# Wo split in row blocks beside the QKV projection, and ten attention batches beside output-projection tiles

## The edit

- The order of the buffers changes: Wo's raw, `hi` and `lo` parts are eight row blocks each. Five raw blocks lie where nothing of the QKV stage is used once the last chunk's x has been split, and three where a QKV weight slot becomes free.
- Five raw blocks of Wo and the o columns of tile 0 are loaded in the third iteration of chunk 3, the other three before its last iteration. In the last iteration ScalarE and VectorE split o of tile 0 and four blocks; the other four are split in step 0. The bias bo is loaded in chunk 0.
- Step t holds batch 22 + t and output tile t, for ten steps; no batch runs without a tile. Six output tiles, in place of eight, are left to `later_programs`, whose x loads, stores, `load_xt` and `split_xt` are put in another order.
- Behind the QKV projection the queue loads o of tile 1, two x tiles and the first half of q, k and v, and the second half behind o of tile 3. The store of chunk 2's o goes from step 1 to step 2.

```diff
...
 TAIL = QKV_ITERS - LAG
+EARLY = ATT_BATCHES - TAIL
+BASE = EARLY * P
...
+LATE = (OUT_TILES - EARLY) // 2
...
     with ExitStack() as stage2:
-        sb(stage2, "wo_hi", [P, KT, HID], F32R)
-        with ExitStack() as unsplit:
-
-            sb(unsplit, "wo_raw", [P, KT, HID])
-        sb(stage2, "wo_lo", [P, KT, HID], F32R)
+        for k in range(4):
...
-            sb(stage2, f"x_tok{u}", [P, HID])
...
+        for s in range(SLOTS):
+            sb(stage2, f"wo_lo{4 + s}", [P, HID], F32R)
+            sb(stage2, f"wo_hi{2 * s}", [P, HID], F32R)
+            sb(stage2, f"wo_hi{2 * s + 1}", [P, HID], F32R)
+        sb(stage2, "wo_lo7", [P, HID], F32R)
+    with ExitStack() as unsplit:
+
+        for k in range(4):
+            sb(unsplit, f"wo_raw{k}", [P, HID])
+        sb(unsplit, "beside_unsplit", [P, 8, HID])
+        for s in range(SLOTS):
+            sb(unsplit, f"wo_raw{4 + s}", [P, HID])
+            sb(unsplit, f"beside_unsplit{s}", [P, 2, HID])
+        sb(unsplit, "wo_raw7", [P, HID])
...
-        loop(eng, 0, FT // 2 - 1, pair)
-        pair(FT // 2 - 1, last=True)
+        loop(eng, 0, EARLY // 2 - 1, pair)
+        pair(EARLY // 2 - 1, last=True)
...
+        def load_wo(k):
+            sp.dma_start(wo_raw[k][:], w_o[k]).then_inc(wo_in[k], 16)
+
         for chunk in range(CHUNKS):
             first = chunk * ITERS
+            last = chunk == CHUNKS - 1
             if chunk == 0:
                 loop(sp, first, ITERS - 2, lambda it: iteration(chunk, it, (it + 2 - first) * SLOTS))
+                sp.dma_start(bo[:], b_o.partition_broadcast(P)).then_inc(bo_in, 16)
...
                 if chunk > 1:
                     store_o(chunk - 2)
+                if last:
+
+                    sp.wait_ge(x_ready, KT * CHUNKS)
+                    for k in (0, 1, 2, 3, 7):
+                        load_wo(k)
+
+                    sp.wait_ge(o_stored, 64)
+                    sp.dma_start(o_lo[0][:].bitcast(F32), o_dram[:, 0:P].rearrange("(k p) t -> p k t", p=P)
+                                 ).then_inc(o_in[0], 16)
                 loop(sp, first + 2, ITERS - 4, lambda it: iteration(chunk, it, (it + 2 - first) * SLOTS))
...
-            for n in range(2):
-                iteration(chunk, first + ITERS - 2 + n, None if last else n * SLOTS)
+            iteration(chunk, first + ITERS - 2, None if last else 0)
+            if last:
+                for s in range(SLOTS):
+
+                    sp.wait_ge(w_ready[s], QKV_ITERS)
+                    load_wo(4 + s)
+            iteration(chunk, first + ITERS - 1, None if last else SLOTS)
         for s in range(SLOTS):
 
             sp.wait_ge(tile_done[s], QKV_ITERS)
-            sp.wait_ge(w_ready[s], QKV_ITERS)
 
         def load_o(t, u):
             cols = at(sp, t * P)
@@ -381,17 +414,12 @@
             sp.dma_start(o_raw[u], o_dram[:, bass.ds(cols, P)].rearrange("(k p) t -> p k t", p=P)
                          ).then_inc(o_in[u], 16)
 
-        load_o(0, 0)
-        for k in range(KT):
-            sp.dma_start(wo_raw[:, k, :], w_o[k]).then_inc(wo_in[k], 16)
-        load_half(CHUNKS - 1, 0)
         load_o(1, 1)
-        sp.dma_start(bo[:], b_o.partition_broadcast(P)).then_inc(bo_in, 16)
         for u in range(2):
             sp.dma_start(x_tok[u][:], x[u * P:(u + 1) * P, :]).then_inc(x_tok_in[u], 16)
-        load_half(CHUNKS - 1, 1)
-
-        def finish_tile(t, u, more):
+        load_half(CHUNKS - 1, 0)
+
+        def finish_tile(t, u, more, behind_o=None):
             row = at(sp, t * P)
...
             if more:
                 load_o(t + 2, u)
+            if behind_o:
+                behind_o()
...
         finish_tile(0, 0, True)
-
-        store_o(CHUNKS - 2)
-        finish_tile(1, 1, True)
-        loop(sp, 1, FT // 2 - 2, pair)
+        finish_tile(1, 1, True, lambda: load_half(CHUNKS - 1, 1))
+
+        finish_tile(2, 0, True, lambda: store_o(CHUNKS - 2))
+        finish_tile(3, 1, True)
+
+        sp.wait_ge(o_stored, 64 * (CHUNKS - 1))
+        loop(sp, 2, EARLY // 2 - 3, pair)
 
         sp.wait_ge(q_packed, ATT_BATCHES)
-        sp.wait_ge(o_stored, 64 * (CHUNKS - 1))
         for u in range(2):
             start["load_o"](sp, u)
         for u in range(2):
-            finish_tile(FT - 2 + u, u, False)
-
-            sp.wait_ge(x1t_stored[u], 16 * FT // 2)
+            finish_tile(EARLY - 2 + u, u, False)
+
+            sp.wait_ge(x1t_stored[u], 16 * EARLY // 2)
             start["load_x"](sp, u)
-            start["load_next_o"](sp, 0, u)
         store_o(CHUNKS - 1)
...
+        before_tail = CHUNKS - 2
+        for chunk in range(CHUNKS - 1):
+            for half in range(2):
+                tail_begins = chunk == before_tail and half == 1
+                loop(pool, half * BATCHES // 2, BATCHES // 2 - int(tail_begins), lambda i: pack(chunk, i, half))
+        pack(before_tail, BATCHES - 1, 1, between=lambda: add_bias(0, 0))
+
         for half in range(2):
             def pair(i):
-                for u in range(2):
-
-                    pack(CHUNKS - 1, i * 2 + u, half, between=lambda: add_bias(i * 2 + u, u))
+                for v in range(2):
+
+                    pack(CHUNKS - 1, i * 2 + v, half, between=lambda: add_bias(i * 2 + v + 1, 1 - v))
             loop(pool, half * BATCHES // 4, BATCHES // 4, pair)
+        add_bias(EARLY - 1, 1)
...
+        def split_wo(k):
+
+            act.wait_ge(wo_in[k], 16)
+            nc.scalar.copy(wo_hi[k][:], wo_raw[k][:]).then_inc(wo_hi_ready, 1)
+
+        def split_o(t, u):
+
+            act.wait_ge(o_in[u], (t - u) * 8 + 16)
+            if not isinstance(t, int) or t > 1:
+
+                act.wait_ge(proj_done, t - 1)
+            if isinstance(t, int) and t == 1:
+                for s in range(SLOTS):
+                    act.wait_ge(tile_stored[s], 16 * QKV_ITERS)
+            src = o_lo[0][:].bitcast(F32) if isinstance(t, int) and t == 0 else o_raw[u]
+            nc.scalar.copy(o_hi[u][:], src).then_inc(o_hi_ready, 1)
+
+        def iteration(chunk, it, split, att, before, o_used, x_changes=False, wo=False):
...
+                if wo and s == SLOTS - 1:
+
+                    split_o(0, 0)
+                    for k in range(4):
+                        split_wo(k)
...
+        act.wait_ge(eps_set, 1)
+
+        def step(t, u, last):
+            b = t + TAIL
+            first = isinstance(t, int) and t == 0
+            if first:
+                split_wo(4)
             exponentials(b)
-            if next_k:
+            if first:
+                for k in range(5, KT):
+                    split_wo(k)
+            if not last:
                 place_k(b + 1)
-
-        batch(TAIL)
-        copy_o(TAIL - 1)
-        copy_probs(TAIL)
-        copy_rows(TAIL)
-        split_o(0, 0)
-        for k in range(KT):
-            split_wo(k)
-        act.wait_ge(eps_set, 1)
-
-        def step(t, u, last):
-            b = t + (TAIL + 1)
-            batch(b)
-            if not last:
                 split_o(t + 1, 1 - u)
             copy_o(b - 1)
-            if not isinstance(t, int) or t > 0:
+            if not first:
                 take_x1t(t - 1, 1 - u)
             copy_probs(b)
             if last:
@@ -610,14 +651,9 @@
             act.wait_ge(norm_step, t * NORM_STEPS + 5)
             nc.scalar.activation(root[:], moments[:, 1:2], ACT.Sqrt, bias=eps[:]).then_inc(root_ready, 1)
         tail(act, step)
-        b = ATT_BATCHES - 1
-        batch(b, next_k=False)
         start["split_hi"](act, 1)
-        copy_o(b - 1)
-        take_x1t(FT - 1, 1)
-        copy_probs(b)
-        copy_rows(b)
-        copy_o(b)
+        copy_o(ATT_BATCHES - 1)
+        take_x1t(EARLY - 1, 1)
...
-        def softmax(b):
...
+            if beside_exp:
+                beside_exp()
...
+            if before_v:
+                before_v()
             place_v(b)
...
+            src = o_lo[0][:].bitcast(F32) if isinstance(t, int) and t == 0 else o_raw[u]
+            nc.vector.tensor_tensor(o_lo[u][:], src, o_hi[u][:].bitcast(F32),
...
+        def split_wo(ks):
+            for k in ks:
...
+        split_wo(range(4))
 
         def step(t, u, last):
-            softmax(t + (TAIL + 1))
+            if isinstance(t, int) and t == 0:
+                softmax(TAIL, lambda: split_wo((4,)), lambda: split_wo(range(5, KT)))
+            else:
+                softmax(t + TAIL)
             if last:
                 start["split_lo"](dve, 0)
             else:
                 split_o(t + 1, 1 - u)
             norm(t, u)
         tail(dve, step)
-        softmax(ATT_BATCHES - 1)
...
-        scores(TAIL, TAIL * SOFTMAX_STEPS)
-        turn_o(TAIL - 1)
-        turn_probs(TAIL)
-        probs_by_v(TAIL)
-        for s in range(SLOTS):
-
-            pe.wait_ge(tile_staged[s], QKV_ITERS)
...
-            b = t + (TAIL + 1)
+            b = t + TAIL
             first = isinstance(t, int) and t == 0
             scores(b, b * SOFTMAX_STEPS)
+            if first:
```

(176 more changed lines are left out.)

## The computation

```python
def _L0_attn_ref(x, Wq, bq, Wk, bk, Wv, bv, Wo, bo):
    q = (x @ Wq.T + bq).reshape(B, S, H, D)       # B=2, S=1024, hidden 1024, H=32, D=32
    k = (x @ Wk.T + bk).reshape(B, S, H, D)
    v = (x @ Wv.T + bv).reshape(B, S, H, D)
    scores = jnp.einsum('bshd,bsgd->bshg', q, k) * inv_sqrt_d     # between the heads of one token
    scores = jnp.where(scores > THRESH, scores, -jnp.inf)
    attn = jax.nn.softmax(scores, axis=-1)
    out = jnp.einsum('bshg,bsgd->bshd', attn, v).reshape(B, S, Hd)
    return out @ Wo.T + bo

x = _layernorm(x + _L0_attn_ref(...))
x = _layernorm(x + _L0_ffn_ref(x, w_gate, w_up, w_down))          # gate and up: 1024 to 2752, down: back to 1024
```

## The kernel as it stood

| | before |
|---|---|
| measured time, median of 3 (lowest to highest) | 2144.82 us (2142.4 to 2147.32) |
| span of the profiled execution | 2140.4 us |
| PE busy | 2083.0 us, 97% |
| DVE busy | 1019.3 us, 48% |
| ACT busy | 790.8 us, 37% |
| POOL busy | 128.5 us, 6% |
| DMA | 249.95 MB, mean 117 GB/s |

### Its profile

How to read it: one execution, slowest core, us unless ns; L and a number is a source line. 1 busy time by engine, 2 the same in 40 slices (tenths; PEclk the granted TensorE clock), 3 DMA queues, 4 the chain that set the end, 5 groups by cost and what they waited for, 6 DMA issues and landing times.

```text
span 2140.4 us, 28600 instructions
## 1 busy us (share of the span) xinstructions
PE 2083.0 (97%) x11136; PEld 1711.9 (80%) x11136; DVE 1019.3 (48%) x1247; ACT 790.8 (37%) x876; POOL 128.5 (6%) x86
## 2 busy tenths in 40 slices
PE   8999999999968999999999999999999999999997
PEld 7878888888857878888888888887788888888885
DVE  3234564565456757343434344466434343434546
ACT  3236666666556743222222222222322222222222
POOL 0001111111112222000000000000000000000000
PEclk9999999999989999999999999999999999999998
DMA  6468569468376367211111112513311111113222
GB/s 203 142 195 235 161 171 232 157 182 212 103 218 181 139 199 249 92 49 49 49 49 49 49 49 82 168 68 113 111 49 49 49 49 49 49 49 133 82 68 92
DMA packets 199880, 249.95 MB, mean 117 GB/s; under 512 B 107280, under 2 KB 156560, under 8 KB 196368
## 3 DMA queue, kind: packets, MB, share of 16 engines
q1 hardware_dynamic: 199824, 249.18, 38.2%
HBM read 190.43 MB, written 58.72 MB: 116 GB/s over the span
## 4 chain that ended last, share of the span: by engine, by line
PE 95%; DVE 3%; issue 1%; ACT 1%; DMA 0%; ACTq 0%; POOL 0%; DVEq 0%; POOLq 0%
PE bank L1616 43%; PE tile_ps L737 25%; PE bank L1638 13%; PE bank L1025 4%; PE proj_ps L821 3%; PE bank L1651 2%; PE pv_ps L768 2%; PE scores_ps L749 1%; PE probs_ps L758 1%; PE o_ps L776 1%; DVE wo_lo L717 0%; DVE x_lo L626 0%; PE bank L1592 0%; PE bank L1669 0%; PE turn_ps L832 0%
## 5 line engine op out<-in xcount | busy, mean ns | idle before, releaser
L1616 PE MATMUL bank<-xt_hi,slot_hi 128*128 128x512 f32 x1376 | 424.1, 389 | 1.3 <-DVE slot_lo L1347 0.7
L1616 PE MATMUL bank<-xt_lo,slot_hi 128*128 128x512 f32 x1376 | 423.7, 389 | 0.0
L1616 PE MATMUL bank<-xt_hi,slot_lo 128*128 128x512 f32 x1376 | 423.6, 389 | 0.0
L1347 DVE TENSOR_TENSOR slot_lo<-raw,slot_hi 128x1024 fp32r<-128x1024 f32 (+2 forms) x124 | 162.3, 1309 | 377.8 <-ACT slot_hi L1189 234.0
L737 PE MATMUL tile_ps<-x_hi,w_hi 128*128 128x512 f32 x768 | 307.2, 400 | 9.4 <-DVE x_lo L626 9.2
L1616 PEld LDWEIGHTS bank<-xt_hi,slot_hi 128*128 128x128 f32 x1376 | 257.9, 188 | 55.3 <-issue 1.1
L1616 PEld LDWEIGHTS bank<-xt_hi,slot_lo 128*128 128x128 f32 x1376 | 258.3, 188 | 53.7
L1616 PEld LDWEIGHTS bank<-xt_lo,slot_hi 128*128 128x128 f32 x1376 | 258.3, 188 | 53.7
L737 PE MATMUL tile_ps<-x_hi,w_lo 128*128 128x512 f32 x768 | 300.6, 391 | 0.0
L737 PE MATMUL tile_ps<-x_lo,w_hi 128*128 128x512 f32 x768 | 299.9, 390 | 0.0
L631 DVE TENSOR_TENSOR w_lo<-w_raw,w_hi 128x1024 fp32r<-128x1024 f32 x96 | 122.7, 1278 | 278.6 <-ACT w_hi L488 278.4
(11 more groups left out here) (122 smaller groups left out, 2161.5 us busy)
## 6 DMA issues: line engine op xcount, KB each, us to landing
w_raw<-in_w_qkv SPq DMA_DIRECT2D x96, 512.0 KB, 3.4
raw<-in_w_gu SPq DMA_DIRECT2D x86, 512.0 KB, 3.3
qkv_scratch<-stage SPq DMA_DIRECT2D x96, 256.0 KB, 2.8
raw<-in_w_d SPq DMA_DIRECT2D x32, 704.0 KB, 4.1
q_in<-qkv_scratch SPq DMA_DIRECT2D x32, 256.0 KB, 6.5
k_in<-qkv_scratch SPq DMA_DIRECT2D x32, 256.0 KB, 9.3
v_in<-qkv_scratch SPq DMA_DIRECT2D x32, 256.0 KB, 12.2
o_scratch<-o_out SPq DMA_DIRECT2D x16, 512.0 KB, 7.7
```

The source lines that it names most:

```text
L1347: return nc.vector.tensor_tensor(dst, src, hi.bitcast(F32), ALU.subtract)
L1616: last = nc.tensor.matmul(ps[:, h * 512:(h + 1) * 512], w[s][:, k, :], xt[:, k, h * 512:(h + 1) * 512], start=(k == 0 and m == 0), stop=(k ...
```

## A guess before measuring

TensorE was taken to set the end, with only its gaps at the hand-over from QKV to be won. 30 + 5 - 12 = 23 us saved from 2144.8 gave 2122 us, range 2112 to 2136.

## On the chip

Change in run time: +0.42%.

The changed kernel took 2154.07 us (median; 2150.54 to 2156.11), the kernel before 2144.18 us (2142.4 to 2147.32). The ratio is 1.0042, 95% interval 1.003 to 1.0053: it is slower by about 10 us. The prediction was 2122 us and faster.

What follows compares the result with a forecast made beforehand.

Steps and rivals of the forecast that it cites:

- TensorE's gaps alone are to be won: Hand-over from QKV projection to attention and output projection: TensorE is gapless before and after; 30.3 of 260 us idle.
- The late tiles, six in place of eight: Output tiles after attention: nearly the same transfers with DMA already at 0.88, so 4 us of loss allowed.
- both long gaps, 8.30 and 7.55 us: Between 540 and 800 us: ScalarE stands at the next o tile's split; loading o ahead was to remove this.
- the second half and the store: After the QKV projection: the second half of q, k, v and the store of o may cost 2 us.
- the first half leaves 2 to 4 us in step 2: Step 2: 3 MB of q, k, v still start only once QKV is stored, leaving perhaps 2 to 4 us.
- step 0 waits 1 to 3 us: First step behind the QKV projection: 1 to 3 us of waiting for splits and transposes.
- The early load of Wo: QKV projection: delayed weights named only within the strongest way to a slower kernel, 2152 us; chance of slower 0.03.
- 5 us of half-clock restarts: After TensorE's gaps at the hand-over: products restarting at half clock cost an estimated 5 us in all, counted as saved.

## Review

### Why the prediction was wrong

The main cause of the slowdown: TensorE runs out of products that do not need chunk 3's o while that o is still on its way through DRAM, and the late tiles, which had no idle time, have 18.4 us of it. The last batch's o must be transposed, copied, stored (issued over 6.84 us, landed 13 us after the first issue), loaded and split before tile 12 can be projected, and VectorE's norm of tile 10 stands behind that split. Before, the store was issued 2.5 us after the batch's last products, at 779 us, and TensorE had tiles 9 to 11 in hand until 813 us: 34 us of cover. After, the store was issued 17 us after them, at 798 us, and TensorE was idle from 806 us: 8 us of cover, and gaps of 13.08 and 3.9 us.

Two parts of the change took the cover away. Tile 9 now runs beside the last batch and is no longer left behind it, which is some 11 us. And the last o is transposed only behind the products of tile 10 and stored only behind the finishing of tile 9. With the transposes and the store put ahead of these and nothing else changed, the store was issued 16.2 us sooner, with 22 us of cover, so 14 of the 25 us lost came back; the gap of 13.08 us fell to 4.19 and the idle time of the late tiles to 8.9 us; the time went from 1.0042 to 1.0024 of the time before (the two intervals overlap a little). With tiles 12 and 13 fed with the o of tiles 10 and 11 in place of their own, and the o of the last two tiles loaded ahead of the transposed x, it went to 0.9999, some 9 us less. With Wo loaded and split early but eight early tiles and the old late part kept, it was 0.996, and the late tiles had no gap. No run kept eight early tiles with the new order, so what the moved tile costs by itself is not measured.

In the profiled executions the miss is 36.9 us: 23 us less were forecast, 13.9 us more measured. The late tiles make 14.4 us of it (4 forecast, 18.4 measured), the steps 10.4 (8 and 18.4), the stretch up to 600 us 5.0 (0 and 5.0), and TensorE's busy time 7.2 (5 less and 2.2 more); the figures are rounded. So the late tiles turned a gain into a loss, but they alone do not explain the miss: with 7.6 us of idle time left there, the kernel only came back to the time before.

Point by point:

- That TensorE's gaps alone are to be won, and that they held 30.3 us between 540 and 800 us: right. The idle time between 600 and 780 us did fall, from 30.3 to 18.4 us. Early Wo by itself gained 6.7 us, 9.1 us of idle time in the steps less 2.7 us more in the QKV projection.
- The late tiles, six in place of eight, were given 4 us, from the DMA share of 0.88. This is the step that failed most: it read the share of busy DMA, and not when the last batch's o is stored and how much work is left to cover its way. They cost 18.4 us. The DMA share over the stretch was lower after (0.58) than before (0.64). Still, order in the queue counts: feeding tiles 12 and 13 early gained nothing by itself (1.0042), since the next pair's o was issued 18 us behind the landed store, after eight loads of transposed x.
- That both long gaps, 8.30 and 7.55 us, are ScalarE at the split of o, and that loading o ahead of the halves and the store closes them: this failed too, for two reasons. The gap of 8.30 us was misread: there ScalarE waited 7.43 us for GpSimd, which waited for the first half of q, k and v, and the split of o behind it did not wait. The data came no sooner after (ScalarE went on at 635.07 us into the execution, and before at 635.51); the gap is 3.88 us because TensorE had products until 639.4 us, and before until 634.0. The gap of 7.55 us was read rightly, but it became 12.90 us: the load of o came a little sooner (4.44 us of wait in place of 8.30), and behind it stands another wait. ScalarE copies batch 24's o into the one `o_out` buffer, which the store of chunk 2's o must have emptied. The queue issued that store at 670.83 instead of 662.36 us, after it had stood for tile 1's store behind 3 MB of q, k and v. With that half moved behind the store the gap was 4.24 us, though a new one of 3.06 us came up. The forecast allowed 2 us for the second half and the store.
- That the first half leaves 2 to 4 us in step 2: the size is right, the 3.88 us above, but a step earlier than forecast; GpSimd waited 7.8 us for v.
- That step 0 waits 1 to 3 us: 2.2 us of idle time between 620 and 640 us. Right.
- The early load of Wo was given no cost in the sum: wrong by about 3 us. TensorE had a gap of 3.17 us from 527.46 us on. The queue had issued the five blocks and the load of o (508 to 516 us) ahead of a store of a QKV tile, and ScalarE stood 7.81 us for that store; with early Wo alone that hundred us had 1.5 us of idle time. The first 200 us had 1.9 us more idle time too, but that stretch varied by 1.6 us among the kernels that share its code, so no cause is given.
- That 5 us of half-clock restarts go away: wrong, since long gaps stayed; TensorE's busy time rose by 2.2 us. After the 12.90 us gap 32 small products took 1.94 us where they take 1.01 at full clock, and the granted clock between 680 and 700 us was 0.68; after the 13.08 us gap eight transposes took 1.94 instead of 0.87 us, and the granted clock between 800 and 820 us was 0.73. TensorE was idle right before each fall. This is what the Trainium skill says, in "TensorE: Matmul & The Clock Gate", section "Why this matters for your kernels", which asks for no long idle gaps between bursts of matmuls, so that the clock does not fall back; the trace agrees.

The gaps of 12.90 and 13.08 us have one form: ScalarE (in the first) or VectorE (in the second) stands at an instruction whose data is on its way, and a short one behind it, which needs nothing of that data, holds TensorE. ScalarE's copy of the probabilities, 0.59 us, came 9.02 us late behind the copy that needed the store. The Trainium skill, "Perfetto Trace Analysis", section "Tensor Engine Instruction (MATMUL, LD_WEIGHTS)", says of these engines that they are "strict FIFO"; the trace agrees.

What stays open: why the first late gap shrank by 8.9 us with the last o transposed and stored sooner, and the median by only 4 to 6 us; and how much of the 6.1 us gap that stayed with all late o loads early would go with the transposed x in another order. No run tried the second.

### What to carry to other kernels

Work that needs nothing new is a reserve. Before moving it into a gap, find the long chain (last producer, store, load, split) that it covers now, and count how many microseconds of independent work are left between the chain's start and its first user; a stretch that shows no idle time may be full only because of that reserve. Look too at what stands between the last producer and the store in each engine's order: here that delay cost 14 us of cover, and the tile that was moved 11. When loads are put in a new order, list every wait of the in-order engines at that place, buffer reuse behind stores included, since taking away the longest shows the next.

### What the runs showed that was not expected

- Taking a 13.1 us gap away by feeding two tiles early changed the time by nothing measurable: the gap went from the transpose of tile 10 to that of tile 12 and was 14.6 us long there, by VectorE's program order.
- The four transfers of a store of chunk 3's o (512 KB each) held the queue for 6.84 us while being issued, and eight loads of transposed x for 14.8 us (6.39 and 8.41 us); a load of o that stood behind the eight was issued at 830 us, and at 811 us when it was put ahead of them.
